# A two-layer graph network: W0's scale two steps later, W1's maxima and dot products in other steps, and four smaller reorderings

### What is the reference?

```python
def reference(x, adj, W0, b0, W1, a1):          # x [3327,512], adj [3327,3327], about 1% ones
    # layer 0
    h = relu(layernorm(x))
    A = (adj != 0)
    deg = A.sum(axis=0)
    x = x + (A @ (h @ W0 + b0)) / deg[:, None]
    # layer 1: graph attention, 4 heads of 512
    h = relu(layernorm(x))
    ht = (h @ W1).reshape(N, 4, 512).transpose(1, 0, 2)
    src = einsum('hnd,hd->hn', ht, a1[:, :512, 0])
    dst = einsum('hnd,hd->hn', ht, a1[:, 512:, 0])
    e = leaky_relu(src[:, :, None] + dst[:, None, :], 0.01) + adj
    att = softmax(e, axis=-1)
    return x + einsum('hij,hjd->hid', att, ht).mean(axis=0)
```

### Which lines change?

Six things are changed. (1) 29 wake-up matmuls in place of 20. (2) In block 0, VectorE scales tiles 18, 20, 22 and 24 into the ring (`scaled0`) and applies the maximum with 0 in its low half; ScalarE leaves out its fp32 Relu of them. TensorE's first five steps wait for one tile's low half at a time, and where a step takes four tiles' statistics two of them are put behind the rest of the step. (3) The two small TensorE operations of W0's maximum go from within block 0's last steps to steps 13 and 14, the scale and W0's conversion to step 15. (4) W1's maxima and dot products go from steps 19 to 23, 27 to 36 and 40 to steps 27 to 35 and 41 to 47; the loads of W1 and a1 follow, and W1's scale goes from step 52 to 51. (5) The sums of groups 2 and 3 of layer 1 go from steps 64 and 68 to 65 and 69. (6) At pair 9 of the attention, ScalarE makes that pair's high half ahead of pair 10's two Relus and the copy behind them.

```diff
-WAKE = 20
+WAKE = 29
-SUM1_STEP = [56, 60, 64, 68, 72, 80]
+SUM1_STEP = [56, 60, 65, 69, 72, 80]
-W0_STEP = PAIRS - 1
+W0_STEP = PAIRS + 1
+BY_TILE = 5
+VECTOR_TILES = [18, 20, 22, 24]
-W1_STEPS = [*range(19, 24), *range(27, 37), 40]
+W1_STEPS = [*range(27, 36), *range(41, 48)]
...
+                def scaled0(t):
+
+                    dve.wait_ge(s_ln, group0(t) + 1)
+                    low0_done(dve, t - R_RING)
+                    nc.vector.tensor_scalar(r_ring[:, t % R_RING], xs[:, t], rs[:, t:t + 1], nb[:, t:t + 1],
+                                            ALU.mult, ALU.add).then_inc(scaled_done, 1)
+
                 def low0(t):
                     dve.wait_ge(h0_hi, t + 1)
-                    dve.wait_ge(relu0_done, t + 1)
+                    if t in VECTOR_TILES:
+                        dve.wait_ge(scaled_done, VECTOR_TILES.index(t) + 1)
+                        nc.vector.scalar_tensor_tensor(out=h0[:, t, 1], in0=r_ring[:, t % R_RING], scalar=0.0,
+                                                       in1=h0[:, t, 0], op0=ALU.max, op1=ALU.subtract
+                                                       ).then_inc(h0_lo[0], 1)
+                        return
+                    relu0_by_act(dve, t)
...
                 for s in range(PAIRS):
-                    if s + 2 < len(STATS0):
-                        for t in range(STATS0[s + 1], STATS0[s + 2]):
-                            stats0(t)
+                    if 2 * s + 2 in VECTOR_TILES:
+                        scaled0(2 * s + 2)
+                    units = range(STATS0[s + 1], STATS0[s + 2]) if s + 2 < len(STATS0) else ()
+                    for t in units[:2]:
+                        stats0(t)
...
+                    for t in units[2:]:
+                        stats0(t)
                     if s == W0_MAX_STEP:
                         w0_maximum()
-                    if s == W0_STEP:
-                        w0_row()
-                        w0_scale()
...
                     if p == 0 and s != EARLY_LOW + 1:
                         block_low(n - 1)
+                    if s == W0_STEP - 1:
+                        w0_row()
+                    if s == W0_STEP:
+                        w0_scale()
...
-                    if s == PAIRS:
+                    if s == W0_STEP:
                         for k in range(KT):
                             w0_low(k)
...
-                    if s == W1_END + 4:
+                    if s == W1_END + 1:
                         w1_row()
...
-                    if s == DEG_STEP - 2:
+                    if s == W1_END + 3:
                         w1_scale()
...
                         if t == t0:
                             act.wait_ge(s_ln, c + 1)
+                    if t in VECTOR_TILES:
+                        return
...
-                    if s == PAIRS:
+                    if s == W0_STEP:
                         for k in range(KT):
                             w0_high(k)
...
-                    if q + 1 < H * PAIRS:
+                    if q == RUN_PAIRS - 1:
+                        exp_e(q + 2)
+                        high(q)
                         rectify(q + 1)
-                    if q == RUN_PAIRS - 1:
                         factor_out()
-                    if h == 0 and p + 2 < PAIRS:
-                        exp_e(p + 2)
-                    high(q)
+                    else:
+                        if q + 1 < H * PAIRS:
+                            rectify(q + 1)
+                        if h == 0 and p + 2 < PAIRS:
+                            exp_e(p + 2)
+                        high(q)
...
+                def first_pair(p):
+
+                    pe.wait_ge(a_ready, p + 1)
+                    for u in range(2):
+                        low0_done(pe, 2 * p + u)
+                        for k in range(KT):
+                            for s in range(2):
+                                mm = nc.tensor.matmul(z_ps[:, k, 0:BW], h0[:, 2 * p + u, s, k * P:(k + 1) * P],
+                                                      a_buf(p)[:, u, 0:BW], start=p == 0 and u == 0 and s == 0,
+                                                      stop=False)
+                    mm.then_inc(a_pe, 1)
...
-                        if n == 0 and k == 1:
-                            pe.wait_ge(s_w0mx, 1)
-                            nc.tensor.transpose(o_ps[0:1, 2, 0:P], w0mx[:], ident[:]).then_inc(w0_turned, 1)
-                        if n == 0 and k == 2:
-                            pe.wait_ge(w0_one, 1)
-                            nc.tensor.matmul(o_ps[:, 2, P:P + 1], w0m[0:1, 0:1].broadcast_to((1, P)),
-                                             ident[0:1, 0:1], start=True, stop=True).then_inc(s_w0max, 1)
...
-                    if p < PAIRS - 2:
+                    if s < BY_TILE:
+                        first_pair(p)
+                    elif p < PAIRS - 2:
                         sum_pair(n, p)
...
+                    if s == W0_STEP - 2:
+                        pe.wait_ge(s_w0mx, 1)
+                        nc.tensor.transpose(o_ps[0:1, 2, 0:P], w0mx[:], ident[:]).then_inc(w0_turned, 1)
+                    if s == W0_STEP - 1:
+                        pe.wait_ge(w0_one, 1)
+                        nc.tensor.matmul(o_ps[:, 2, P:P + 1], w0m[0:1, 0:1].broadcast_to((1, P)),
+                                         ident[0:1, 0:1], start=True, stop=True).then_inc(s_w0max, 1)
```

More of the change, by code:

```diff
@@ L373, in gnn_kernel @@
         relu0_done = sem("relu0_done")
+        scaled_done = sem("scaled_done")
         h0_hi = sem("h0_hi")
@@ L501, in low0_done, with group0, relu0_by_act @@
             eng.wait_ge(h0_lo[t % 2], t // 2 + 1)
+        def group0(t):
+            return [t0 <= t < t1 for t0, t1 in GROUPS0].index(True)
+        def relu0_by_act(eng, t):
+            eng.wait_ge(relu0_done, t + 1 - sum(v < t for v in VECTOR_TILES))
         def w1_scored(eng, c):
@@ L684, in low0 @@
                     pool.wait_ge(h0_hi, t + 1)
-                    pool.wait_ge(relu0_done, t + 1)
+                    relu0_by_act(pool, t)
                     nc.gpsimd.tensor_tensor(h0[:, t, 1], r_ring[:, t % R_RING], h0[:, t, 0],
@@ L1641, in _ @@
                         own_spread()
-                    if s == W1_END + 3:
+                    if s == W1_END + 1:
                         pe.wait_ge(s_wmx, 2)
@@ L1645, in _ @@
                         nc.tensor.transpose(o_ps[0:2, 2, 0:P], wmx1[:], ident[:]).then_inc(w1_turned, 1)
-                    if s == W1_END + 6:
+                    if s == W1_END + 2:
                         pe.wait_ge(w1_one, 1)
```

### What does the profiler show before the change?

One profiled execution on the slowest core, in us unless ns is written; L12 is line 12 of the kernel. 1 busy time (PEld: TensorE's weight loads), 2 busy tenths in 40 slices (PEclk: granted clock), 3 DMA queues, 4 the chain that ended last, 5 costly groups with the idle time before them and its releaser, 6 DMA issues.

```text
span 662.9 us, 9521 instructions; the slowest of 8 cores (656.2 to 662.9 us)
## 1 busy us (share of the span) xinstructions
PE 641.4 (97%) x3530; PEld 330.0 (50%) x3530; DVE 468.8 (71%) x831; ACT 357.9 (54%) x769; POOL 97.8 (15%) x123
## 2 busy tenths in 40 slices
PE   5998999999999999979999999989999999999998
PEld 2343444444444444434445765545555555555554
DVE  6997699768756235674445778889999897788141
ACT  5785996656585443342331558456677565654010
POOL 2454254323345110000000000000000000000000
PEclk8999999999999999989999999999999999999999
DMA  8997679999798700854652394001110000000001
GB/s 257 323 303 212 174 220 286 285 272 315 223 294 254 203 1 16 178 139 111 120 106 79 91 232 113 1 0 48 64 48 17 1 1 0 1 1 1 0 1 52
DMA packets 69567, 83.57 MB, mean 126 GB/s; under 512 B 30480, under 2 KB 37648, under 8 KB 69520
## 3 DMA queue, kind: packets, MB, share of 16 engines
q1 hardware_dynamic: 69520, 82.95, 45.0%
HBM read 75.27 MB, written 0.85 MB: 115 GB/s over the span
## 4 chain that ended last, share of the span: by engine, by line
PE 77%; DVE 11%; ACT 4%; DMA 4%; issue 2%; SPq 1%; POOL 0%; DVEq 0%; ACTq 0%; POOLq 0%
PE z_ps L1680 30%; PE z_ps L1513 30%; PE o_ps L1574 9%; PE o_ps L1783 4%; DMA m_reg<-adjT_in 2%; DMA s_reg<-x_in 2%; DVE bst L711 1%; PE z_ps L1783 1%; DVE bst L855 1%; DVE h_reg L716 1%; DVE m_reg L990 1%; ACT s_reg L1315 1%; ACT x_reg L1321 1%; DVE h_reg L996 1%; DVE m_reg L1014 1%
## 5 line engine op out<-in xcount | busy, mean ns | idle before, releaser
L1680 PE MATMUL z_ps<-h_reg,x_reg 128*128 128x416 f16 x1248 | 222.1, 339 | 2.7 <-DVE s_reg L1030 1.8
L1680 PEld LDWEIGHTS z_ps<-h_reg,x_reg 128*128 128x128 f16 x1248 | 121.4, 98 | 99.9 <-issue 3.4
L1513 PE MATMUL z_ps<-x_reg,h_reg 128*128 128x512 fp8e4 x592 | 131.2, 379 | 1.1 <-DVE x_reg L735 1.1
L1513 PE MATMUL z_ps<-m_reg,h_reg 128*128 128x512 fp8e4 (+1 forms) x576 | 108.8, 346 | 5.5 <-DVE m_reg L823 3.6
L1513 PEld LDWEIGHTS z_ps<-x_reg,h_reg 128*128 128x128 f16 x592 | 57.5, 98 | 69.7 <-DVE x_reg L735 1.8
L1513 PEld LDWEIGHTS z_ps<-m_reg,h_reg 128*128 128x128 f16 x576 | 55.4, 99 | 50.4 <-issue 10.5
L1377 ACT ACTIVATE h_reg<-m_reg 128x832 f16<-128x832 f32 x52 | 46.6, 895 | 48.6 <-PE z_ps L1680 36.9
L1368 ACT ACTIVATE m_reg<-o_ps,dot_junk 128x416 f32<-128x416 f32 x104 | 66.5, 691 | 11.6 <-DVE m_reg L1014 5.0
L1574 PE MATMUL o_ps<-m_reg 128*128 128x512 f16 x312 | 71.2, 379 | 0.7 <-DVE m_reg L823 0.7
L1513 PE MATMUL z_ps<-own_reg,h_reg 128*128 128x512 fp8e4 x288 | 65.3, 385 | 6.1 <-POOL h_reg L686 6.1
L996 DVE TENSOR_TENSOR h_reg<-m_reg,h_reg 128x832 f16<-128x832 f32 x52 | 53.0, 1019 | 13.0 <-ACT h_reg L1377 12.5
(11 more groups left out here) (199 smaller groups left out, 708.5 us busy)
## 6 DMA issues: line engine op xcount, KB each, us to landing
m_reg<-adjT_in SPq DMA_DIRECT2D x48, 512.0 KB, 8.0
s_reg<-adjT_in SPq DMA_DIRECT2D x30, 512.0 KB, 8.3
s_reg<-W_in SPq DMA_DIRECT2D x36, 256.0 KB, 6.9
s_reg<-x_in SPq DMA_DIRECT2D x26, 256.0 KB, 5.1
x_reg<-x_in SPq DMA_DIRECT2D x12, 512.0 KB, 13.4
h_reg<-adjT_in SPq DMA_DIRECT2D x10, 416.0 KB, 5.4
x_reg<-a_in SPq DMA_DIRECT2D x4, 512.0 KB, 6.8
m_reg<-adjT_in SPq DMA_DIRECT2D x7, 256.0 KB, 4.9
```

The source lines that it names most:

```text
L1513: mm = nc.tensor.matmul(z_ps[:, k, 0:width(n)], h0[:, 2 * p + u, s, k * P:(k + 1) * P], a_buf(g)[:, u, 0:width(n)], start=p == 0 and u == ...
L1680: mm = nc.tensor.matmul(z_ps[:, k, 0:OWN], h1[:, 2 * p + u, hs, k * P:(k + 1) * P], hl_ring[:, q % HL_RING, ps, u], start=q in starts and ...
```

### How long did it take before?

| | |
|---|---|
| time, median of 3 runs | 665.85 us (663.95 to 739.99) |
| profiled execution: its time, span of its slowest core | 664.66 us, 662.9 us |
| spans of the 8 cores | 656.2 to 662.9 us; granted clock 0.992 (the 662.9 us core) to 1.000 (the 656.2 us core) |
| busy of that span | TensorE 641.4 us, VectorE 468.8, ScalarE 357.9, GpSimd 97.8 |
| TensorE busy in 80 to 275 us | all of it |
| granted TensorE clock | 0.91 in 0 to 20 us, 0.71 in 290 to 295, 0.61 in 295 to 300, 1.00 elsewhere from 20 us on |
| wake-up matmuls | 20, from 2.35 us, in 5.98 us; the first of the work at 12.78 us |
| 16 matmuls of a step at 299.66 us | 3.61 us |

### Faster or slower?

The kernel now needs 0.55% more time.

The changed kernel takes 670.2 us, the kernel before 666.05 us (medians of 22 executions each). Without the slow executions (four of the kernel before and two of the changed one, all above 720 us), the ratio is 1.0055, with a 95% interval of 1.0041 to 1.0069. The changed kernel is slower by about 3.7 us. The profiled execution took 666.89 us; its cores span 657.6 to 665.1 us.

What follows compares the result with a forecast made beforehand. TensorE was taken to bound the kernel, busy 641.4 of 662.9 us. Terms: 665.85 - 5.5 (turn to block 5) - 1 (attention) + 2 (block 0 and W0, net) - about 1 (scatter among cores) = 660.3 us, range 654 to 668.

Steps and rivals of the forecast that it cites:

- W1's chunks move to steps where VectorE has room and should cost nothing: W1's maxima and dot products on VectorE, moved to other steps: claimed to cost nothing.
- its way to the other side: Step-15 wait costs clock in full, block 0 ends no earlier, W1 loads hold up an evacuation: about 671 us; slower: 0.03.
- Block 0 was to gain about 2.5 us: Block 0: four Relus taken from ScalarE and more wake-up matmuls save about 2.5 us of waits and starting clock.
- The wait for W0 that was to cost 3 to 5.5 us: Ahead of the first projection: W0 converted after two steps of degrees, TensorE idle some 4 us, clock about 2 us.
- The turn from block 4 to block 5: Sums in step 65 let block 4's evacuation go first: 6.4 us off this core, some 5.5 in the slowest.
- The attention's gain: Attention, pair 9's high half ahead of two Relus: shortens waits of 1.8 and 0.9 us by about 1.

### Why was the prediction wrong?

The forecast was a gain of about 1% (660.3 us, 654 to 668); measured were 670.2 us against 666.05, a loss of 0.55%. The main cause: W1's maxima, dot products and scale, moved to other steps, put two new waits ahead of blocks' evacuations. With only the load of head 3's rows of a1 moved from step 35 to 39 of the DMA queue's list, and only VectorE's W1 scale moved from step 51 to 52, all else as changed, the kernel took 658.54 us, 0.9944 of the kernel before: 7.4 us of the changed kernel's time went with these two waits (by the two ratios, each known to within 0.2%).

- **"W1's chunks move to steps where VectorE has room and should cost nothing": the step that failed.** The chunks are W1's maxima and dot products. The step asked whether VectorE had time for them, and in steps 27 to 35 it had: with only a load moved in the DMA queue's list, as told below, that stretch took 55.45 us, as fast as before (55.58). It did not ask what else moves with them. The load of a1 for head 3 reuses the room of head 1 and so waits for head 1's last dot product, which moved from step 29 to 34, while the load's place in the queue's list moved from step 30 to 35. Before, the a1 loads of heads 2 and 3 had two shorter waits (at most 4.6 to 6.5 us, by core), ended by 142 us on core 0, with block 2's evacuation still 35 us off. After, one wait of 8.4 to 12.3 us stands shortly ahead of that evacuation: no adjacency was issued from 157 to 170 us on core 0, VectorE sat idle for 6.17 us for want of it, and TensorE waited 5.3 us for block 2's evacuation. With that load alone four steps later the kernel took 0.9987 of the kernel before, where the changed kernel took 1.0055: 4.5 us less. The prediction had seen this kind of thing only in its way to the other side ("the moved W1 loads hold up a block's evacuation"), at 671 us and outside its range. That 671 us is near the measured time owes something to luck: a wait for W0 that it counted did not come, and the scale of W1, which cost time, was not in it.
- **The scale of W1.** The diff moves it from step 52, where it stands behind block 3's evacuation, to step 51, ahead of it, and moves TensorE's spread of the maximum to step 50, behind the last sums of block 3. So VectorE waited until the block's end (5.55 us on core 0) with the evacuation behind it, and TensorE waited 2.0 us on every core, at a granted clock below 1.00 on five of the eight in the 20 us around it. The prediction did not price it at all. With the scale alone put back to step 52 the stretch around that turn (from the first projection in step 41 to that in step 54) fell from 59.7 to 56.3 us and the time by 0.39% (2.6 us). On cores 1 and 5 a third, smaller wait (2.6 and 1.6 us) for W1's maximum itself came on top; no run moved it alone.
- **Block 0 was to gain about 2.5 us and lost about 2.** Relieving ScalarE of four Relus was taken for a gain since ScalarE's serial Relus seemed to hold the low halves. But VectorE, which got the work, had no room: on core 0 its busy time in 8 to 66 us rose from 50.6 to 54.1 us, and ScalarE's fell from 44.0 to 38.6. Its last low half ended at 59.43 us instead of 53.59, and TensorE waited 1.5 us for it. TensorE did start 1.25 us sooner (11.61 instead of 12.86 us, mean of the cores), and the granted clock was 1.00 on every core in the first 20 us, instead of 0.91 on six of the eight. But TensorE caught up with VectorE, waited 3.7 us on core 0 for two low halves, and the clock was 0.91 in 20 to 40 us on three cores, core 0 among them. With block 0 alone as before (20 wake-up matmuls, all Relus by ScalarE, waits by pairs) the first projection started at 74.4 us instead of 76.5, and the kernel took 0.3% less. The start alone would not show it, as it differs by 1 us between executions of the same code; the times do, by 0.5 to 3.5 us.
- **The wait for W0 that was to cost 3 to 5.5 us did not come.** The first projection needs W0 converted, and the later scale was to make it late. That rested on a step counted wrong: the conversion is in step 14, behind one step's degrees on ScalarE, not two. On core 0 W0's low halves were done at 76.43 us, and the projection began at 77.43. Together with block 0 the forecast had about 2 us lost, and 1.3 us were lost up to the first projection; that this is near is luck, since one part was to gain and lost, and the other was to lose and did not.
- **The turn from block 4 to block 5: right, but too large for the metric.** Sums put behind the evacuation take away the wait and the fall of the clock: from the first projection in step 54 to that in step 67 the mean of the cores fell by 3.7 us, and on the core shown in the page before by 6.6 us, where 6.4 were forecast. In the slowest core it was to be 5.5 us; with only these sums moved in the kernel before, it took 0.9956 of its time, 2.9 us less, and the mean span of its cores fell by 2.1 us. The term was read from the core on which the turn cost most, and too much of that was carried over to the slowest core.
- **The attention's gain was 1.75 us instead of 1**, on every core: pair 9's high half ahead of two Relus takes the 1.8 us wait away.

In sum over the mean of the cores of the two profiled executions: 3.7 + 1.75 gained, 1.3 + 1.8 + 3.7 lost, and the last matmul ends 1.2 us later. The slowest core lost more than the mean, since the queue's wait differs by core: over 20 executions of the changed kernel the cores' spans have a mean of 662.8 us and the slowest one of 667.4, 4.5 us more; with head 3's rows of a1 four steps later in the list the slowest is only 2.0 us above the mean. Even without the two waits the kernel gained 3.7 us and not the 5.5 forecast.

### What carries over to other kernels?

When work moves to other steps, list what must follow it, on each engine, before asking whether there is room: a load that reuses the moved work's buffer, and a short chain through another engine. In a list that is worked off in order, one wait placed too early stops everything behind it: here unrelated loads in the DMA queue (12.3 us on core 0) and a block's evacuation on VectorE (5.55 us). The cure was one number each. And work taken from a busy engine is no gain if the one that gets it is busier still: in block 0 ScalarE was busy for 44.0 of 58 us and VectorE for 50.6.

### What did the runs show of the hardware?

The same VectorE operation has two durations in the new block 0. On core 0 of the changed kernel the scaling of a tile (128x512, fp32) and the low half that follows (two inputs) read:

```profile
43.54 0.53 DVE L727 TENSOR_SCALAR s_reg<-x_reg,rs,nb 128x512 f32<-128x512 f32 x1
...
47.77 1.51 DVE L727 TENSOR_SCALAR s_reg<-x_reg,rs,nb 128x512 f32<-128x512 f32 x1
...
51.47 0.69 DVE L734 SCALAR_TENSOR_TENSOR h_reg<-s_reg,h_reg 128x512 f16<-128x512 f32 x1
...
57.80 1.63 DVE L734 SCALAR_TENSOR_TENSOR h_reg<-s_reg,h_reg 128x512 f16<-128x512 f32 x1
```

GpSimd's operations on the same core near them:

```profile
47.85 1.16 POOL L696 TENSOR_TENSOR h_reg<-s_reg,h_reg 128x512 f16<-128x512 f32 x1 [2.08 <-ACT h_reg L1294]
48.97 0.90 POOL L688 TENSOR_TENSOR s_reg<-s_reg,m_reg 128x256 uint32<-128x256 uint32 x1
...
57.61 1.28 POOL L696 TENSOR_TENSOR h_reg<-s_reg,h_reg 128x512 f16<-128x512 f32 x1 [0.61 <-ACT h_reg L1294]
```

The long ones lie beside an operation of GpSimd and end soon after it (49.28 after 49.01, 59.43 after 58.89); the short ones start while GpSimd is idle. The Trainium skill, page "SBUF — State Buffer", section "Who interferes with whom", says that VectorE and GpSimd share a port pair, that a VectorE instruction with two SBUF inputs contends there with a GpSimd instruction that reads SBUF, and that in VectorE's 2-port modes whoever issues first gets the pair for the whole instruction while the other blocks. The rows of the low half, with its two inputs, agree with it as far as GpSimd's rough spans can tell (GpSimd's operation starts at 57.61, VectorE's long one at 57.80). The scaling has one input, and no row shows in which mode it runs; the long one at 47.77 starts 0.08 us ahead of GpSimd's operation beside it. No run took GpSimd's work away to show the cause. Four of the eight such operations in the new block 0 of this core took 0.5 to 1 us longer than their like, which may be part of what block 0 lost.

A wait of TensorE does not cost the same clock each time. After the same 2.03 us wait at the turn to block 4, cores 0, 3 and 5 kept a granted clock of 1.00 in 236 to 256 us, and the other five had 0.91 to 0.95. Two of them, neither with another wait within 15 us before:

```profile
core 0: us, PE busy (x) PEld busy (x) DVE busy (x) ACT busy (x) POOL busy (x), PEclk, DMA share, GB/s
236.00:256.00 20.00, 17.97 (x88) 8.22 (x87) 7.13 (x21) 8.77 (x34) 3.15 (x7) 1.00 0.32 102
...
core 7: us, PE busy (x) PEld busy (x) DVE busy (x) ACT busy (x) POOL busy (x), PEclk, DMA share, GB/s
236.00:256.00 20.00, 18.20 (x81) 8.02 (x82) 7.60 (x20) 6.47 (x31) 2.69 (x6) 0.91 0.11 41
```

In 18.20 us of busy time core 7 made 81 matmuls; core 0 made 88 in 17.97. So one and the same short wait sets the cores apart; what decides which of them lose clock, these rows do not show.
